# Attention probabilities of two query tiles turned on DVE and through DRAM instead of on TensorE

## The diff under test

The probabilities of units 0 and 1 (query tiles 3 and 2) are no longer transposed by TensorE. DVE turns each of their 32x32 blocks in place of the block (turn_blocks), into halfway. One transfer writes halfway to a DRAM scratch, and four transfers, one for each 32 partitions, read it back into turned with the blocks in transposed order (exchange). Unit 2 still takes the way over TensorE, in three banks instead of up to four. The exponentials of ScalarE return their row sums to den, so the folds on GpSimd and the reduce on DVE are gone. probs has one buffer for units 0 and 1 and one for unit 2. turned_last, the place of unit 2's transposed blocks, is in the memory of turned[0]. The products with the values move to the first and second slot of the next group, and the projections are shared out over the slots anew. SyncE's transfers of tokens and results are placed between the exchanges.

```diff
-        turned = sb("turned", [P, 2, HG, S])
+
+
+        probs_wide = sb("probs_wide", [P, HG, S])
+        probs_last = sb("probs_last", [P, HG, 3 * P])
+        probs = (probs_wide, probs_wide, probs_last)
+        halfway = [sb(f"halfway{u}", [P, Q, HG, NT - u, P // Q]) for u in range(2)]
...
 
-        def turns(u):
-
-            return 3 if u == LAST_UNIT else HG
-
-        def blocks(u, j):
-
-            if u < LAST_UNIT:
-                return [(j, kt * P) for kt in range(NT - u)]
+        TURNS = 3
+        EXCHANGES = 16 * Q
+
+        def blocks(j):
+
             return [(2 * j, 0), (2 * j, P), (2 * j + 1, 0), (2 * j + 1, P)] if j < 2 else [(h, 2 * P) for h in range(HG)]
...
-        SHARES = (2, 1)
+
+        SHARES = ((2, 1), (3, 1), (4, 3))
...
         def turned_in(kind, slot):
 
-            return 0 if kind == "first" and slot == 0 else turns((slot - 1) % UNITS)
+            return TURNS if slot % UNITS == 0 and not (kind == "first" and slot == 0) else 0
...
+        parked_dram = [nc.dram_tensor(f"parked_probs{u}", (P, HG * (NT - u) * P), FP32).ap() for u in range(2)]
...
+            def exchange(grp, u):
+
+                sp.wait_ge(blocked, (2 * grp + u + 1) * HG)
+                if grp and u == 0:
+                    sp.wait_ge(weighed, grp)
+                if grp and u == 1:
+                    sp.wait_ge(av_done, grp)
+                w = P // Q
+                sp.dma_start(parked_dram[u], halfway[u][:, :, :, :, :].rearrange("p j h k c -> p (j h k c)")).then_inc(parked[u], 16)
+                sp.wait_ge(parked[u], (grp + 1) * 16)
+                for j in range(Q):
+                    sp.dma_start(turned[u][j * w:(j + 1) * w, :, :, :, :].rearrange("p i h k c -> p i (h k c)"),
+                                 parked_dram[u].rearrange("(i r) (j n) -> r i j n", i=Q, j=Q)[:, :, j, :]).then_inc(exchanged[u], 16)
...
+                    exchange(grp, 0)
...
+                        load_tokens(vc[:, 1 - odd, :, :], ctx_in, b + 1, ctx_loaded)
+                    exchange(grp, 1)
...
-            def add(out, in0, in1, done):
-                pool.tensor_tensor(out, in0, in1, ALU.add).then_inc(done, 1)
-
-            def fold_unit(b, g, u):
-
-                n, grp, par = b * SLOTS + g * UNITS + u, b * NG + g, (g * UNITS + u) % 2
-                wait_apart(pool, const_step, CONSTS, exp_done, n * HG + HG)
-                if u == 0 and not (isinstance(grp, int) and grp == 0):
-                    wait_apart(pool, const_step, CONSTS, den_done, grp)
-                half, quarter = P // 2, P // 4
...
-            def exps(n, slot, heads):
-                u, par = slot % UNITS, slot % 2
+                nc.scalar.activation(turned_last[:, j, :], bank(kind, ("t", slot, j))[:, :], ACT.Copy).then_inc(leaves(kind, ("t", slot, j)), 1)
+
+            def exps(b, kind, slot, heads):
+                (g, u), par = divmod(slot, UNITS), slot % 2
+                n, grp = b * SLOTS + slot, b * NG + g
                 for h in heads:
-                    if h == 0 and not (isinstance(n, int) and n < 2):
-                        act.wait_ge(folded, n - 1)
+                    if h == 0 and u < 2 and n:
+                        act.wait_ge(blocked, (2 * grp + u) * HG)
+                    if h == 0 and u == 2 and grp:
+                        act.wait_ge(*is_ready(b, kind, ("t", slot - 2, TURNS - 1)))
                     act.wait_ge(shifted, n * HG + h + 1)
                     for i, (qt, c0, c1) in enumerate(tiles_of(u)):
-                        done = nc.scalar.activation(probs[:, par, h, c0:c1], score_ps[:, h, c0:c1], ACT.Exp, scale=-1.0,
-                                                    bias=shift[:, par, h, i:i + 1])
+                        done = nc.scalar.activation(probs[u][:, h, c0:c1], score_ps[:, h, c0:c1], ACT.Exp, scale=-1.0,
+                                                    bias=shift[:, par, h, i:i + 1], accum_out=den[:, g % 2, h, qt:qt + 1])
                     done.then_inc(exp_done, 1)
...
+            def turn_blocks(b, g, u):
+
+                grp = b * NG + g
+                if grp:
+                    dve.wait_ge(parked[u], grp * 16)
+                for h in range(HG):
+                    dve.wait_ge(exp_done, (b * SLOTS + g * UNITS + u) * HG + h + 1)
+                    nc.vector.transpose(halfway[u][:, :, h, :, :].rearrange("p j k c -> p k j c"),
+                                        probs[u][:, h, 0:(NT - u) * P].rearrange("p (k j c) -> p k j c", j=Q, c=P // Q)).then_inc(blocked, 1)
...
             def reciprocals(n):
 
-                wait_apart(dve, ident_made, 1, folds, n * FOLDS)
-                nc.vector.tensor_reduce(den[:, :, :], fold[:, :, :, 0:P // 4], AXIS_X, ALU.add).then_inc(den_done, 1)
-                dve.wait_ge(den_done, n)
-                nc.vector.reciprocal(rden[:, :, :], den[:, :, :]).then_inc(recip_done, 1)
+                dve.wait_ge(exp_done, n * UNITS * HG)
+                if n > 1:
+                    dve.wait_ge(rden_spread, n - 1)
...
+                    if u == 0 and begun:
+                        reciprocals(grp)
+                    if u < 2:
+                        turn_blocks(b, g, u)
...
-            def weigh(g, u, par, half):
-
+            def weigh(grp, u, half):
+
+                g = grp % NG
+                if u < 2:
+                    pe.wait_ge(exchanged[u], (grp + 1) * EXCHANGES)
                 for qt, c0, _ in tiles_of(u):
                     for kt in range(qt + 1):
                         for h in range(HG):
-                            j = [j for j in range(turns(u)) if (h, c0 + kt * P) in blocks(u, j)][0]
-                            n = blocks(u, j).index((h, c0 + kt * P))
-                            done = nc.tensor.matmul(out_ps[h * HD:(h + 1) * HD, qt * P:(qt + 1) * P],
-                                                    vc[:, half, kt, g * P + h * HD:g * P + (h + 1) * HD],
-                                                    turned[:, par, j, n * P:(n + 1) * P], start=(kt == 0), stop=(kt == qt))
+                            out = out_ps[h * HD:(h + 1) * HD, qt * P:(qt + 1) * P]
+                            values = vc[:, half, kt, g * P + h * HD:g * P + (h + 1) * HD]
+                            if u < 2:
+                                done = nc.tensor.matmul(out.rearrange("p (i c) -> p i c", i=Q), values, turned[u][:, :, h, kt, :],
+                                                        start=(kt == 0), stop=(kt == qt))
+                            else:
+                                j = [j for j in range(TURNS) if (h, c0 + kt * P) in blocks(j)][0]
+                                n = blocks(j).index((h, c0 + kt * P))
+                                done = nc.tensor.matmul(out, values, turned_last[:, j, n * P:(n + 1) * P], start=(kt == 0), stop=(kt == qt))
...
-                    if not (kind == "first" and slot < 2):
-                        if slot == 0:
-                            for j in range(HG):
-                                if j + RING >= HG:
-                                    pe.wait_ge(*had_left(b, kind, ("t", SLOTS - 1, j)))
-                        else:
-                            wait_left(b, kind, [("t", slot - 1, j) for j in range(turned_in(kind, slot - 1))])
-                        if u == 2 and grp_begun(kind, g):
-                            pe.wait_ge(attn_scaled, grp)
-                        if kind == "first" and slot == 2:
+
+                    of = half if g else 1 - half
+                    if u == 0 and grp_begun(kind, g):
+                        if grp > 1:
+                            pe.wait_ge(attn_scaled, grp - 1)
+                        if kind == "first" and g == 1:
                             wait_left(b, kind, keys("V"))
-                        done = weigh((slot - 2) // UNITS % NG, (slot - 2) % UNITS, slot % 2, half if slot >= 2 else 1 - half)
-                        if u == 1:
-                            done.then_inc(av_done, 1)
+                        weigh(grp - 1, 0, of)
+                    if u == 1 and grp_begun(kind, g):
+                        wait_left(b, kind, [("t", slot - 1, j) for j in range(TURNS)])
+                        weigh(grp - 1, 2, of).then_inc(weighed, 1)
+                        weigh(grp - 1, 1, of).then_inc(av_done, 1)
                     banks = turned_in(kind, slot)
...
+            pe.wait_ge(attn_scaled, B * NG - 1)
+            weigh(B * NG - 1, 0, half)
             pe.wait_ge(exp_done, B * SLOTS * HG)
-            for j in range(2):
+            for j in range(TURNS):
                 turn(b, kind, SLOTS, j)
-            wait_left(b, kind, [("t", SLOTS - 1, j) for j in range(HG)])
-            weigh(NG - 1, 1, 0, half)
-            turn(b, kind, SLOTS, 2)
+            weigh(B * NG - 1, 1, half)
 
 
```

More of the change, by code:

```diff
@@ L25 @@
 UNITS = 3
+Q = 4
 TERMS = ((0, 0), (0, 1), (1, 0))
@@ L100, in attention_phase @@
         causal_add = sb("causal_add", [P, S])
-        probs = sb("probs", [P, 2, HG, S])
```

(129 more changed lines are left out.)

32 lines of the change are left out of this document (1 added, 31 removed).

## The computation

```python
x = x + attn(layernorm(x), ctx)           # x, ctx: (8, 512, 512) f32
x = x + V2(U2(gelu(V1(U1(layernorm(x)))+b1)))+b2   # 512 -> 128 -> 2048 -> 128 -> 512
# attn, 16 heads of 32, causal:
scores = jnp.einsum('bhqd,bhkd->bhqk', qh, kh) / jnp.sqrt(HEAD_DIM)
scores = jnp.where(causal, scores, -jnp.inf)
out = jnp.einsum('bhqk,bhkd->bhqd', jax.nn.softmax(scores, axis=-1), vh)
# then out @ Wo.T + bo
```

## The kernel as it stood

| what | value |
|---|---|
| time, median of 3 | 1052.78 us (1051.09 to 1052.81) |
| profiled execution, time | 1050.95 us |
| profiled execution, span | 1049.1 us |
| PE / DVE / ACT / POOL busy, whole span | 97 / 60 / 65 / 44% |
| PE, DVE, ACT, POOL busy of the 88 us from 218 to 306 | 87.16, 50.92, 58.53, 51.36 us |
| share of the DMA engines in that stretch | 0.22 |
| granted TensorE clock in that stretch | 1.00 of full speed |
| DVE copy from ring to turned, 128x512 and 128x384 | 0.690 and 0.557 us |
| DVE reduce of fold to den | 0.675 us |

### Profiler output for the unedited kernel

How to read it: one execution, slowest core, us unless ns; L and a number is a source line. 1 busy time by engine, 2 the same in 40 slices (tenths; PEclk the granted TensorE clock), 3 DMA queues, 4 the chain that set the end, 5 groups by cost and what they waited for, 6 DMA issues and landing times. The chain is left out here.

```text
span 1049.1 us, 21029 instructions
## 1 busy us (share of the span) xinstructions
PE 1012.8 (97%) x8101; PEld 778.5 (74%) x8101; DVE 626.6 (60%) x1722; ACT 682.4 (65%) x1363; POOL 460.8 (44%) x388
## 2 busy tenths in 40 slices
PE   5999999999999999999999999999988999999998
PEld 5776777777777777777777777777776777777776
DVE  4546556556556655665665466545785767676654
ACT  4557566666766666576667666665755667777675
POOL 1254655556565556556655655565741001100100
PEclk9999999999999999999999999999999999999999
DMA  8101221221113022111302212023328257645346
GB/s 281 41 1 41 65 58 41 81 42 52 72 46 77 31 92 41 52 71 42 81 22 101 41 42 82 2 41 122 102 42 200 84 118 161 155 128 119 87 99 136
DMA packets 46374, 83.68 MB, mean 80 GB/s; under 512 B 6082, under 2 KB 6594, under 8 KB 46147
## 3 DMA queue, kind: packets, MB, share of 16 engines
q1 hardware_dynamic: 37826, 65.56, 20.2%
q0 software_dynamic: 8448, 16.78, 10.1%
HBM read 57.16 MB, written 16.78 MB: 70 GB/s over the span
## 5 line engine op out<-in xcount | busy, mean ns | idle before, releaser
L710 DVE CUSTOM_DVE_ANT_0 score_ps<-score_ps,causal_add 128x128 f32<-128x128 f32 (+3 forms) x512 | 233.9, 524 | 92.0 <-PE score_ps L969 91.5
L569 ACT ACTIVATE turned<-ring 128x512 f32<-128x512 f32 (+1 forms) x256 | 135.3, 568 | 209.7 <-PE ring L976 209.7
L486 POOL TENSOR_TENSOR fold<-probs 128x1024 f32<-128x1024 f32 (+1 forms) x126 | 178.9, 1430 | 191.3 <-ACT probs L579 191.3
L579 ACT ACTIVATE probs<-score_ps,shift 128x128 f32<-128x128 f32 (+3 forms) x512 | 234.2, 552 | 2.2 <-DVE shift L710 2.2
L976 PE MATMUL ring<-ident,probs 128*128 128x128 f32 x1280 | 181.9, 278 | 6.2 <-DVE xnT L695 3.9
L976 PEld LDWEIGHTS ring<-ident,probs 128*128 128x128 f32 x1280 | 141.7, 140 | 43.5 <-issue 19.4
L486 POOL TENSOR_TENSOR fold<-fold 128x512 f32<-128x512 f32 (+1 forms) x94 | 138.1, 1469 | 7.0
L701 DVE COPY turned<-ring 128x512 f32<-128x512 f32 (+1 forms) x96 | 62.0, 646 | 116.2 <-PE ring L976 114.4
L1264 DVE TENSOR_TENSOR hT<-gelu,hT 128x512 fp32r<-128x512 f32 x128 | 87.9, 689 | 70.1 <-ACT hT L1251 69.9
L1244 ACT ACTIVATE gelu<-psf,b1c 128x512 f32<-128x512 f32 x128 | 88.2, 689 | 48.8 <-PE psf L1385 44.9
L1394 PE MATMUL psf<-hT,wkT 128*128 128x512 f32 x384 | 108.6, 398 | 2.3 <-DVE hT L1264 1.8
(11 more groups left out here) (126 smaller groups left out, 1375.7 us busy)
## 6 DMA issues: line engine op xcount, KB each, us to landing
xbuf<-in_x_dram SPq DMA_DIRECT2D x8, 1024.0 KB, 5.4
vc<-in_ctx_dram SPq DMA_DIRECT2D x8, 1024.0 KB, 5.3
xres<-bo_all SPq DMA_DIRECT2D x8, 1024.0 KB, 4.7
xres<-in_x_dram POOLq DMA_DIRECT2D x8, 1024.0 KB, 9.2
x_scratch<-xres SPq DMA_DIRECT2D x32, 256.0 KB, 2.0
vc<-x_scratch SPq DMA_DIRECT2D x32, 256.0 KB, 8.2
y<-in_L_ffn_b_dram SPq DMA_DIRECT2D x8, 1024.0 KB, 9.8
y<-x_scratch POOLq DMA_DIRECT2D x8, 1024.0 KB, 9.3
```

The source lines that it names most:

```text
L486: pool.tensor_tensor(out, in0, in1, ALU.add).then_inc(done, 1)
L569: nc.scalar.activation(turned[:, (slot - 1) % 2, j, 0:width], bank(kind, ("t", slot, j))[:, 0:width], ACT.Copy).then_inc(leaves(kind, ("t" ...
L579: done = nc.scalar.activation(probs[:, par, h, c0:c1], score_ps[:, h, c0:c1], ACT.Exp, scale=-1.0, bias=shift[:, par, h, i:i + 1])
L710: done = nc.vector.tensor_tensor_reduce(out=score_ps[:, h, c0:c1], in0=score_ps[:, h, c0:c1], in1=causal_add[:, S - (c1 - c0):S], scale=1. ...
```

## Measured

The edit cost 3.4% of the run time.

The changed kernel takes 1087.26 us (median of 4 runs, 1085.92 to 1092.57) against 1052.8 us, a ratio of 1.0341 (95% interval 1.0303 to 1.0379). 1007 us had been forecast, with a range of 965 to 1070.

What follows compares the result with a forecast made beforehand. TensorE bounded attention; the new limit was to be a loop through DRAM, 21.5 us per group against TensorE's 20.1. Saving 1.6 us in 30 groups (48 us), less some 3 us at the end, gave about 1007 us, range 965 to 1070.

Steps and rivals of the forecast that it cites:

- TensorE as the bound: Attention stage before the change: TensorE busy 87.16 of 88 us, DVE at 58%, the DMA engines at 22%.
- the work taken from it: TensorE: 28 of 40 probability transposes gone in each of 32 groups, 3.0 us per group, 96 us in all.
- floor of 957 us: Kernel time if all the removed TensorE transposes were saved, 20.1 us per group; not expected in full.
- DVE's block transposes: Eight per group on DVE, estimated at 5.0 us; DVE then at 16.4 of 20.1 us, still under TensorE.
- 5 us of copies per group: ScalarE was to lose three quarters of its copies, 5 us per group, while each exponential also returns a sum.
- the trip of tile 3's probabilities through DRAM: Write and reads back in sequence, about 11 us with issue, from 5.3 to 5.4 us per megabyte.
- The warning: Strongest way to slower: write and reads contend, exchange 14 us, cycle 24.5 us per group, kernel 1095 us; slower overall 0.26.
- Where the loop closes: Tile 3's write may start only when the previous group's last unit has been weighed, in the second slot.
- 10.5 had been estimated: Time in us from tile 3's product, at the start of the next first slot, to the next write.
- A uniform loop: DRAM trip plus compute back to the next write: 21.5 us per group, saving 1.6 us in each of 30 groups.
- The end: End of attention, where the exchange stands open: some 3 us taken off the saving.

## Looking back

### Why the prediction was wrong

- **What was right: TensorE as the bound and the work taken from it.** 28 of 40 transposes per group at 0.107 us had been valued at 96 us, for a floor of 957 us. With all exchanges (the transfers to DRAM and back) after the first group left out, the changed kernel took 986.3 us: 66.5 us of gain. The rest of the 96 us went into short waits inside the slots: a batch took 84.3 us there, where 93.3 - 4 x 3.0 = 81.3 had been counted on, and TensorE was idle for 5.3 us of it, against 0.8 before.
- **DVE was sized right, ScalarE was not, at no cost.** DVE's block transposes were estimated at 0.69 and 0.56 us and took 0.665 and 0.544, and DVE bounded nothing: it was busy 62.2 of the 84.3 us. ScalarE had been said to lose 5 us of copies per group. Six of its eight copies went, at 0.568 us each, so 3.4 us, and the row sums took as much back. It was busy 56.0 of the 84.3 us.
- **The step that failed: the trip of tile 3's probabilities through DRAM at about 11 us, in every group.** It was sized from 1 MB loads that had the DMA engines nearly to themselves (5.3 to 5.4 us each; the DMA share was 0.22). The change raises that share to 0.75 to 0.78, mostly by its own 3.5 MB per group. In three of four groups of a batch the size nearly held: the trip took 11.4 to 13.5 us (writes 3.8 to 5.8 us, reads 7.4 to 8.7, where 5.3 to 5.4 had been taken for each). In the fourth it took 15.1 to 17.5 us, as the reads (10.0 to 11.9 us) found the engines taken by GpSimd's transfer of x into xres. The fourth group is also the shortest: at the start of the fifth batch 11.7 us were there to hide the trip, and it took 15.6.
- **The warning came true in part, and its number partly by luck.** A trip of 14 us and 1095 us had been named as the strongest way to slower, for contention with tile 2's exchange and the token loads. So long a trip came about in one group of four, and mainly through GpSimd's transfer: with tile 2's exchange left out, first groups still waited 4.9 to 6.5 us. 1095 lies near 1087 because the end and the clock cost what had not been counted.
- **Where the loop closes was named wrongly, at no cost.** It had been put at the weighing of the group before, in the second slot. In the fifth batch's first group that ended at about 419.7 us, and the blocks of tile 3 were done on DVE at 419.9; the write was issued at 419.96. So the write waited as much for the blocks as for the memory. From the products at 411.19 to the write were 8.8 us, 10.5 had been estimated.
- **A uniform loop was the wrong picture.** Third and fourth groups had room (23.3 and 19.1 us, no wait). First groups waited 3.5 to 5.9 us and second groups 2 to 4 at tile 2's products, because the batch's other transfers lie there. With the residual's and the token transfers cut to a quarter, exchanges kept whole, the kernel took 1022.9 us instead of 1087.3. With the residual's alone it took 1049.7, with the tokens' alone 1063.4. So sharing with the kernel's own transfers accounts for 64 of the 101 us that the exchanges cost.
- **Waits cost more than their length.** TensorE waited 83.4 us for the reads, yet the span is 100.1 us over that of the kernel without exchanges. TensorE's busy time for the same 7205 instructions was 25.7 us longer (936.6 against 910.9), at a mean granted clock of 0.957 against 0.995. After a wait of 3.90 us the granted clock was 0.50 for 3 us, and 32 products took 1.94 us instead of 1.08. The Trainium skill (TensorE: Matmul & The Clock Gate, "Part 1: The HAM clock gate") says that the throttled state is the default and activity releases it; the trace agrees, with the 0.50 right behind the idle stretch.
- **The end was put at 3 us and cost 24.** The last group has no work behind which to hide its exchange. From its last scores to the second phase were 47.3 us, against 23.3 before. The last trip also queued behind a reload of 1 MB and a small strided one: its write was issued 3.3 us after the products that it had to wait for, and landed 15.2 us after the issue instead of 4.9. Moving the reload forward two groups halved that wait (19.1 to 9.4 us) and gained nothing (1088.9 us), since an earlier exchange waited longer.
- **The last batch was counted like the others.** Its groups waited 5.9, 1.9 and 6.9 us, and up to its last scores it took 90.1 us, against 73.4 before. The loads of the second phase's weights and the reload stand between its exchanges.

Of the 80 us by which the forecast missed, 59 lie ahead of the last scores, where 11.0 us were lost and 48 should have been saved, and 21 behind them.

The main cause, outright: TensorE waits for the transfers through DRAM, which are late where the kernel's other transfers occupy the DMA engines, and at the end, where nothing hides them. Without these transfers the change is worth 66.5 us; with them it loses 34.5 us. With the other transfers at a quarter (1022.9 us), 37 us were left against the kernel without exchanges (986.3 us). By the spans, 19.0 of them lie ahead of the last batch's first scores and 17.7 behind. Waits of 6.7, 8.8 and 2.2 us remained in that batch, where the weights and the reload had not been cut. How much of the 19.0 is the trip by itself and how much the quarter that was left stays open.

### What to carry to other kernels

A trip through DRAM that is to hide behind compute is priced with the transfers that will be in flight beside it, and each of its two halves at its own rate, not at that of a single load in a quiet profile. It is checked in the shortest slot and in the one where the kernel's own loads lie. An exchange of every group also has to be paid once in the open at the end of the loop. The last pass is priced by itself: here the change was still 5.6 us ahead when it began. If TensorE bounds the kernel and has to wait, count the clock that it loses as well as the wait.

### What the runs showed of the hardware

The same busy share of the DMA engines stood for very different throughput. Four stretches in which one transfer filled the engines: a load of 1 MB of ctx and GpSimd's transfer that adds x to xres (kernel before, 240 to 241 and 221 to 226 us), a write of tile 3's blocks and its reads back (changed kernel, 442.4 to 444.2 and 447.7 to 451.4 us):

```profile
DMA packets 200, 0.41 MB, mean 410 GB/s; under 512 B 0, under 2 KB 0, under 8 KB 200
DMA packets 450, 0.92 MB, mean 184 GB/s; under 512 B 0, under 2 KB 0, under 8 KB 450
DMA packets 91, 0.75 MB, mean 414 GB/s; under 512 B 0, under 2 KB 0, under 8 KB 0
DMA packets 459, 0.87 MB, mean 236 GB/s; under 512 B 52, under 2 KB 52, under 8 KB 459
```

The engines' busy share was 98% or more in all four. The load, GpSimd's transfer and the reads all move 2 KB pieces, so the size of the piece is not what sets them apart. Why the reads back run at little over half the rate of the load, no run shows.

This is the DMA share and GB/s of the changed kernel from 395 to 412 us, in slices of 0.425 us, and under it the packets of GpSimd's queue (q0) and SyncE's (q1), from 399.7 to 404.3 and from 404.4 to 406.5 us:

```profile
DMA  3409979982199389999999999999999999999998
GB/s 145 159 34 376 545 308 443 443 347 97 58 82 96 48 130 188 183 202 212 212 198 207 222 246 275 251 246 309 337 212 241 255 202 198 241 212 376 448 405 333
...
q0 software_dynamic: 355, 0.73, 98.9%
q1 hardware_dynamic: 3, 0.02, 0.9%
...
q0 software_dynamic: 146, 0.30, 76.2%
q1 hardware_dynamic: 111, 0.23, 33.4%
```

From 397 to 399 us most bytes are tile 3's write; then come GpSimd's transfer, both together, the reads, and in the last four slices, at 333 to 448 GB/s, tile 2's write. The Trainium skill (DMA: Bandwidth & Descriptors, "Issuing engines are not separate DMA queues") says that transfers issued from SyncE and from GpSimd run on the same 16 DMA engines and interleave. The runs agree: the packets of both stand side by side from 404.4 us on, and with GpSimd's transfer and the setting of xres cut to a quarter, the wait for SyncE's reads in first groups fell from between 3.5 and 5.9 us to between 1.2 and 2.5 us.

The row sum from an exponential on ScalarE is an instruction of its own, 0.216 us each (changed kernel, 200 to 700 us, tiles 3 and 2):

```profile
L577 ACT ACTIVATION_READ_ACCUMULATOR probs_wide<-score_ps,shift 128x1 f32 x168 | 36.3, 216 | 0.0
```

With 16 of them in a group that is about 3.4 us of ScalarE, as much as its fewer copies gave back (six per group at 0.568 us).
